# A transformer layer with attention and mixed experts: reports of slot groups, semaphores of the last gathers, and operands read from a PSUM bank

## The chip, the cores and the metric

The kernel runs on one core of one Trainium2 chip. The metric is the device time of one execution in microseconds (us). Engines are named as the profile names them: PE is TensorE's matrix multiplication and PEld its loads of weights, DVE is VectorE, ACT is ScalarE, POOL is GpSimd, SP is SyncE, which here issues most of the transfers.

## The reference

Input is x with 2 x 1024 tokens of 128 numbers. What is computed, cut to what matters here:

```
x = x + attention(layernorm(x))           # 8 heads, 4 "circuits"; not touched by the change
x = x + ffn(layernorm(x))

def ffn(h):                               # h: 2048 x 128
    s = sigmoid(h @ gate_w.T)             # 64 experts
    pick 4 of 8 expert groups, then the 8 best experts of a token by s + bias
    share = 2.5 * s[picked] / sum(s[picked])
    routed = sum over the 8 experts of share * expert(h)    # silu(h Wg') * (h Wu') Wd', width 88
    return routed + shared_expert(h)      # the same form, width 176
```

Everything is float32. The kernel computes an expert only for the tokens that chose it.

## The kernel before, in words

The tokens are worked in 16 tiles of 128, or four chunks of 512 (four tiles each). The attention part runs chunk by chunk, and at its end the router of each chunk runs. What follows is the part that the change touches.

**Slots.** Each pair of token and chosen expert gets a slot, a row of 128 numbers in DRAM (slot_rows). Slots of one expert stand together in pages of 128. Chunks 0 and 1 use the first half of the slots, chunks 2 and 3 the second; each half is 32 groups of four pages, so there are 64 groups. For each tile `pos` holds, for each token and expert, the slot's number or zero (128 x 64), and `rw` the expert's share (128 x 64). `pos8` has a token's eight slot numbers, largest first, and `rows8` the rows they mean. GpSimd scatters the normalised tokens to their slots with indirect DMAs (L99, 128 of them).

**Steps.** TensorE works through the 64 groups, one a step (s = 0 to 63). In step s it turns the slots of group s + 1 (L627, four transposes into a bank), multiplies group s by the experts' first weights (L646), turns the hidden rows of group s - 1 (L657) and multiplies those of group s - 2 by the second weights (L666). ScalarE copies the turned slots out (L438), applies silu to two halves (L447) and copies the turned hidden rows out (L453). VectorE multiplies the two halves (L512). The finished rows are copied by ScalarE (L459) or, from step 26 on, by VectorE (L518), and SyncE stores them in place of the slots (L387, `store`). The order on every engine is written out by hand. The turned slots go to banks 0 and 1 in turn from s = 8 on (`xT_bank`).

**Reports.** When the store of a group has landed, SyncE counts it in the semaphore groups_stored (`landed`, L391). In SyncE's queue, `landed(s - 3)` stands behind `store(s)`.

**Weights of a token tile.** In steps 10 to 25 VectorE makes the shares of one token tile a step (`weights_of`): it compares `pos` with the eight slot numbers (L526, 128 x 512), multiplies by `rw` (L529) and sums (L532).

**Gathers and adds.** GpSimd gathers the finished rows back, 128 indirect DMAs (L427) numbered m = 0 to 127. Thirty-two belong to one chunk, in the order k = 7 to 0 (place in `pos8`), four tiles for each k. Before each new k, GpSimd waits until as many groups are reported as the chunk's rows of that k need (`groups_due`, worked out by the kernel from the largest slot number). From m = 32 on it also waits for VectorE's add m - 32, since 32 buffers are used in turn. VectorE adds each gathered row block, times its share, to x (L543, `add_back`): two adds in each step from step 26 on, with a wait for a batch of four gathers. After the last step come the shared expert (L680 to L689, L557, L565) and the remaining adds. SyncE stores the 16 tiles of x (L408), each when its last add is done.

Of the kernel before, what the change touches and what calls it, by code (L numbers as in the profile page):

```python
# [16 lines left out]
P = 128  # L17
# [85 lines left out]
def build(nc, x_d, wqkv_d, bqkv_d, wout_d, bout_d, qw_d, phase_d, gates_d, logit_d,  # L103
# [13 lines left out]
    with ExitStack() as whole:  # L117
        def sem(name):
            return whole.enter_context(nc.semaphore(name))

        def keep(name, shape, dt=F32):
            return whole.enter_context(nc.sbuf_tensor(name, shape, dt))

        x = keep("x", [P, TILES, E])
        ident = keep("ident", [P, P])
        wall = keep("wall", [P, W_COLS])
        xn2 = keep("xn2", [P, TILES, E])
        rw = keep("rw", [P, TILES, NE])
        pos = keep("pos", [P, TILES, NE])
        pos8 = keep("pos8", [P, TILES, 8])  # L130
        rows8 = keep("rows8", [P, TILES * 8], U32)
        tile_col = keep("tile_col", [1, 2, HALVES * P], I32)
        groups_due = keep("groups_due", [1, NCHUNK, 8], U32)
        w_loaded, slots_filled = sem("w_loaded"), [sem(f"slots_filled{h}") for h in range(HALVES)]
        bank = [whole.enter_context(nc.psum_tensor(f"bank{n}", [P, 512], F32)) for n in range(8)]

        attention(nc, x_rows, wqkv_d, bqkv_d, wout_d, bout_d, qw_d, phase_d, gates_d, logit_d,
                  gw_d, gbias_d, v_d, k_d, q_d, y_d, wpack_d, slots_d, out_rows, wall, w_loaded, x, xn2, rw,
                  pos, pos8, rows8, tile_col, groups_due, slots_filled, ident, bank)


def attention(nc, x_rows, wqkv_d, bqkv_d, wout_d, bout_d, qw_d, phase_d, gates_d, logit_d,
              gw_d, gbias_d, v_d, k_d, q_d, y_d, wpack_d, slots_d, out_rows, wall, w_loaded, x, xn2, rw,
              pos, pos8, rows8, tile_col, groups_due, slots_filled, ident, bank):
    with ExitStack() as ctx:
# [9 lines left out]
        def front(*shape):  # L155
# [197 lines left out]
        back_in = [sem(f"back_in{n}") for n in range(RUN // BATCH)]  # L353
        slot_xT_ps, slot_xT_ready, up_ps, gate_ready, hid_ready, hidT_ps, hidT_ready, down_ps, slot_y_ready = (
            sem(n) for n in ("slot_xT_ps", "slot_xT_ready", "up_ps", "gate_ready", "hid_ready", "hidT_ps",
                             "hidT_ready", "down_ps", "slot_y_ready"))
        match_ready, wk_ready, added, groups_stored, stored = (
            sem(n) for n in ("match_ready", "wk_ready", "added", "groups_stored", "stored"))
# [7 lines left out]

        def xT_bank(s):
            return 0 if s < EARLY else s % 2
# [4 lines left out]
        def tiles_sync(sp):  # L373
# [22 lines left out]
            for s in range(LAST):  # L396
                if s + X_RING < LAST:
                    load(s + X_RING)
                store(s)
                if s >= RING - 1:  # L400
                    landed(s - RING + 1)
            for s in range(LAST - RING + 1, LAST):
                landed(s)
# [7 lines left out]
        def tiles_gpsimd(pool):  # L411
            pool.wait_ge(due_ready, 1)
            pool.wait_ge(r_ps, 2 * NCHUNK)
            for m in range(NCHUNK * PAIRS):
# [9 lines left out]
                if m >= RUN and m % BATCH == 0:  # L424
                    pool.wait_ge(back_in[m % RUN // BATCH], 16 * BATCH * (m // RUN))
                at_k = bass.IndirectOffsetOnAxis(ap=rows8[:, n * 8 + k:n * 8 + k + 1], axis=0)
                nc.gpsimd.indirect_dma_start(out=back[:, m % BACK, :], out_offset=None, in_=slots_d[q // 2][:, :],  # L427
                                             in_offset=at_k).then_inc(back_in[m % RUN // BATCH], 16)

        def tiles_scalar(act):  # L430
            a_ = nc.scalar

            def transposed(s, r2):
                act.wait_ge(slot_xT_ps, s + 1)
                if not isinstance(s, int) or s >= 2:
                    act.wait_ge(up_ps, 2 * s - 2)
                bk = xT_bank(s) if isinstance(s, int) else r2
                a_.activation(slot_xT[:, r2, :], bank[bk][:, :], ACT.Copy).then_inc(slot_xT_ready, 1)  # L438
# [10 lines left out]
            def hidden_transposed(s, r2):  # L449
# [3 lines left out]
                a_.activation(hidT[0:NI, r2, :], bank[6][0:NI, :], ACT.Copy).then_inc(hidT_ready, 1)  # L453

# [18 lines left out]
            def others():  # L473
# [5 lines left out]
                with act.Fori(0, TILES // STEPS) as i:  # L479
                    for k in range(STEPS):  # L480
                        s = i * STEPS + WEIGHTS_FROM + k
                        step(s, (WEIGHTS_FROM + k) % STEPS)
# [19 lines left out]
        def tiles_vector(dve):  # L502
# [18 lines left out]
            def weights_of(q, i):  # L521
                n = q * S + i
                mine, slots = pos[:, bass.ds(n, 1), :], pos8[:, bass.ds(n, 1), :].rearrange("p a k -> p (a k)")
                share = rw[:, bass.ds(n, 1), :]
                dve.wait_ge(wk_ready, n + 1)
# [8 lines left out]
            def add_back(q, half, c, waits=True):  # L534
# [3 lines left out]
                if waits and c % BATCH == 0:  # L538
                    dve.wait_ge(back_in[c // BATCH], 16 * BATCH * (2 * q + half + 1))
# [28 lines left out]
            def main():  # L568
                for s in range(IN_TAIL, WEIGHTS_FROM):
                    hidden(s, s % 2)  # L570
                v.tensor_copy(tick[:, 1:2], tick[:, 0:1]).then_inc(wk_ready, 1)
# [4 lines left out]
                dve.wait_ge(wk_ready, TILES + 1)  # L576
# [10 lines left out]
                for s in range(ADDS_FROM + 2 * RUN, LAST + 2):  # L587
# [3 lines left out]
                    for m in range(m, m + 2):  # L591
                        add_one(m)
# [15 lines left out]
        def tiles_tensor(pe):  # L608
# [10 lines left out]
            def transpose_x(s, r8):  # L619
                pe.wait_ge(slot_x_in[r8], s // X_RING * 16 + 16 if isinstance(s, int) else (s - r8) * 2 + 16)  # L620
                if isinstance(s, int) and 1 <= s <= EARLY:
                    pe.wait_ge(slot_xT_ready, s)
                elif not isinstance(s, int) or s >= 2:
                    pe.wait_ge(slot_xT_ready, s - 1)
                bk = xT_bank(s) if isinstance(s, int) else r8 % 2
                for n in range(GROUP):
                    ins = t.transpose(bank[bk][:, n * P:(n + 1) * P], slot_x[:, r8, n, :], ident[:, :])  # L627
# [236 lines left out]
        def _(pool):  # L864
# [52 lines left out]
            for n in range(0, TILES, TILES // 2):  # L917
                k = c.step(g.memset(pos[:, n:n + TILES // 2, :], 0.0))
            c.after(k)

            def blank_slots(n):
                h, a = n // BLANKS, n % BLANKS
                blank = slots_d[h].rearrange("(a p r) e -> a p (r e)", a=BLANKS, p=P)
                g.dma_start(blank[a], pos[:, :, :].rearrange("p n e -> p (n e)")).then_inc(slots_blank[h], 16)  # L924
# [1090 lines left out]
```

## Time and profile before

| what | us |
|---|---|
| timed runs, median of 3 | 533.39 (532.71 to 535.4) |
| profiled execution, first to last instruction (its span) | 531.3 |
| PE busy in it | 430.2 (81%) |
| DVE busy | 364.2 (69%) |
| POOL busy | 304.3 (57%) |
| ACT busy | 270.4 (51%) |

For the profiled execution the span is the time on record. A share of busy time is a mean over stages with different limits, so it doesn't say what ends last; the chain of waits does, and the timeline of an engine shows where it stood still. Views by line group instructions of one line of the program; "idle before" is the time in which the engine did nothing just before them.

### The profile page before, as it was taken

The page shows a single profiled execution, that of the slowest core. Times are in us where ns is not written, and L with a number is a line of the kernel's source. Part 1 is how long each engine was busy: PE and PEld are TensorE (multiplying, and loading weights), DVE is VectorE, ACT ScalarE, POOL GpSimd, SP SyncE. Part 2 cuts the span into 40 slices and gives each one's busy share as a digit, 9 for nine tenths or more (in the row PEclk, how much of TensorE's full clock was granted, in tenths as well). Part 3 has the DMA queues.
Part 4 walks back from the last instruction along what each step waited for, and adds up shares of the span by engine and source line. Part 5 has one row for each costly group of instructions (what it writes and reads, how often), then busy time and mean ns, then how long its engine had stood idle before and what let it go on. Part 6 is the DMA issues. An engine that isn't in the chain of part 4 may idle for free.

```text
span 531.3 us, 12132 instructions
## 1 busy us (share of the span) xinstructions
PE 430.2 (81%) x3688; PEld 350.7 (66%) x3689; DVE 364.2 (69%) x1008; ACT 270.4 (51%) x483; POOL 304.3 (57%) x364
## 2 busy tenths in 40 slices
PE   5494898999988894947438689999999999999930
PEld 2242845874676354837137679999999999997520
DVE  5887255686689898964954935888666666666742
ACT  5882466458635662024115457777656566663200
POOL 8830220023120077777777777877777775777774
PEclk9699589859975898667657989999999999999975
DMA  8239939858892149489582546767777776754142
GB/s 199 48 129 221 257 123 295 109 177 309 229 273 15 41 127 231 88 224 332 170 257 83 156 149 221 232 209 236 217 227 230 226 229 211 228 174 153 43 113 55
DMA packets 107996, 96.20 MB, mean 181 GB/s; under 512 B 34482, under 2 KB 82866, under 8 KB 107954
## 3 DMA queue, kind: packets, MB, share of 16 engines
q1 hardware_dynamic: 94290, 61.95, 43.7%
q0 software_dynamic: 12800, 33.57, 19.2%
q8 instruction: 23, 0.38, 0.3%
q10 hardware_dynamic: 864, 0.14, 0.2%
q14 instruction: 19, 0.16, 0.1%
HBM read 44.25 MB, written 51.38 MB: 180 GB/s over the span
## 4 chain that ended last, share of the span: by engine, by line
PE 55%; DVE 23%; DMA 9%; ACT 7%; issue 4%; SPq 1%; POOL 1%; POOLq 0%; DVEq 0%
PE bank L646 14%; PE bank L666 10%; PE bank L627 5%; PE bank L657 5%; PE bank L1753 4%; DMA yin<-y_rows 2%; PE bank L1733 2%; DMA vbd<-slot_rows,rows 2%; PE bank L1811 2%; DMA y_rows<-mix 1%; PE bank L1821 1%; DVE x L543 1%; DMA kbd<-k_strips 1%; DVE wall L1105 1%; PE bank L1795 1%
## 5 line engine op out<-in xcount | busy, mean ns | idle before, releaser
L99 POOL DMA_INDIRECT slot_rows<-xn,rows x128 | 130.9, 1023 | 70.1 <-issue 38.1
L427 POOL DMA_INDIRECT vbd<-slot_rows,rows x128 | 127.7, 997 | 43.9 <-issue 30.8
L646 PE MATMUL bank<-wall,amp 128*128 x512 | 90.9, 322 | 7.1 <-DVE sh_hid L512 4.3
L646 PEld LDWEIGHTS bank<-wall,amp 128*128 128x128 f32 x512 | 79.5, 196 | 8.5 <-issue 8.3
L924 POOL DMA_DIRECT2D slot_rows<-pos x32 | 17.4, 561 | 91.2 <-ACT wall L1530 56.9
L512 DVE TENSOR_TENSOR sh_hid<-ex,bank 128x176 f32<-128x176 f32 x128 | 42.5, 336 | 37.6 <-ACT ex L447 30.8
L666 PE MATMUL bank<-wall,amp 88*128 x512 | 67.7, 275 | 0.5 <-DVE qs L518 0.5
L666 PEld LDWEIGHTS bank<-wall,amp 88*128 88x128 f32 x512 | 62.4, 192 | 1.3 <-issue 1.2
L438 ACT ACTIVATE amp<-bank 128x512 f32<-128x512 f32 x64 | 38.1, 596 | 32.8 <-PE bank L627 32.8
L447 ACT ACTIVATE ex<-bank 128x176 f32<-128x176 f32 x128 | 40.5, 317 | 24.0 <-PE bank L646 22.8
L1753 PEld LDWEIGHTS bank<-qs,kbd 128*32 128x32 f32 x1024 | 47.0, 208 | 8.4 <-DMA kbd<-k_strips 5.4
L1753 PE MATMUL bank<-qs,kbd 128*32 128x16 f32 x1024 | 47.4, 249 | 5.6 <-DMA kbd<-k_strips 4.5
L543 DVE SCALAR_TENSOR_TENSOR x<-vbd,wk,x (+1 forms) x128 | 38.4, 344 | 15.9 <-DMA vbd<-slot_rows,rows 15.4
L518 DVE COPY qs<-bank 128x512 f32<-128x512 f32 x40 | 27.7, 691 | 28.9 <-PE bank L666 27.4
L453 ACT ACTIVATE amp<-bank 88x512 f32<-88x512 f32 x64 | 38.0, 593 | 9.9 <-PE bank L657 3.4
L627 PE MATMUL bank<-ident,kbd 128*128 128x128 f32 x256 | 40.2, 280 | 0.8 <-ACT amp L438 0.8
L1105 DVE TENSOR_TENSOR wall<-bank,wall 128x512 f32<-128x512 f32 x48 | 31.1, 686 | 14.0 <-ACT wall L1540 6.2
L657 PE MATMUL bank<-ident,sh_hid 128*88 128x128 f32 x256 | 39.3, 277 | 0.0
L627 PEld LDWEIGHTS bank<-ident,kbd 128*128 128x128 f32 x256 | 31.4, 147 | 1.2 <-issue 1.1
L657 PEld LDWEIGHTS bank<-ident,sh_hid 128*88 128x88 f32 x256 | 30.2, 124 | 2.0
L1811 PE MATMUL bank<-vbd,ex 64*32 64x128 f32 x512 | 21.8, 305 | 4.3 <-issue 4.2
L1540 ACT ACTIVATE wall<-wall,ones,gain 128x512 f32<-128x512 f32 x32 | 23.5, 800 | 1.2 <-DVE wall L1092 1.2
(273 smaller groups left out, 711.4 us busy)
## 6 DMA issues: line engine op xcount, KB each, us to landing
slot_rows<-pos POOLq DMA_DIRECT2D x32, 512.0 KB, 5.7
kbd<-slot_rows SPq DMA_DIRECT2D x64, 256.0 KB
slot_rows<-qs SPq DMA_DIRECT2D x64, 256.0 KB
wall<-in_wpack SPq DMA_DIRECT2D x22, 256.0 KB
q_strips<-wall SPq DMA_DIRECT2D x16, 256.0 KB
qs<-q_strips SPq DMA_DIRECT2D x16, 256.0 KB
k_strips<-wall SPq DMA_DIRECT2D x8, 256.0 KB, 3.5
kbd<-k_strips SPq DMA_DIRECT2D x16, 128.0 KB, 6.5
```

Of the source, the lines that this page charges most:

```text
L99: g.indirect_dma_start(out=slots_d[m // 2][:, :], out_offset=at_k, in_=xn2[:, i, :], in_offset=None)\
L427: nc.gpsimd.indirect_dma_start(out=back[:, m % BACK, :], out_offset=None, in_=slots_d[q // 2][:, :], in_offset=at_k).then_inc(back_in[m % ...
L438: a_.activation(slot_xT[:, r2, :], bank[bk][:, :], ACT.Copy).then_inc(slot_xT_ready, 1)
L447: a_.activation(gate[:, r2, 2 * b:2 * b + 2, :], src[:, :, 0:NI], ACT.Silu).then_inc(gate_ready, 1)
L453: a_.activation(hidT[0:NI, r2, :], bank[6][0:NI, :], ACT.Copy).then_inc(hidT_ready, 1)
L512: v.tensor_tensor(hid[:, r2, 2 * b:2 * b + 2, :], gate[:, r2, 2 * b:2 * b + 2, :], src[:, :, NI:2 * NI], ALU.mult).then_inc(hid_ready, 1)
L543: v.scalar_tensor_tensor(out=to, in0=row, scalar=share, in1=to, op0=ALU.mult, op1=ALU.add)\
L627: ins = t.transpose(bank[bk][:, n * P:(n + 1) * P], slot_x[:, r8, n, :], ident[:, :])
L646: ins = t.matmul(bank[bk + n // 2][:, n % 2 * 2 * NI:(n % 2 + 1) * 2 * NI], slot_xT[:, r4 % 2, n * P:(n + 1) * P], up_cols[:, :, bass.ds(a ...
L657: ins = t.transpose(bank[6][0:NI, n * P:(n + 1) * P], hid[:, r4 % 2, n, :], ident[:, :])
L666: ins = t.matmul(bank[7][:, n * E:(n + 1) * E], hidT[0:NI, r4 % 2, n * P:(n + 1) * P], wall[0:NI, bass.ds(at[n], E)], start=True, stop=True)
L1753: ins = t.matmul(bank[6][32 * n4:32 * n4 + 32, n1 * 16:n1 * 16 + 16], kbd[:, :, :, n].rearrange("p s h -> p s h"), qs[:, :, :, n], start=T ...
```

## The change

Five things are changed.

1. `landed(s - 1)` stands behind `store(s)`, where `landed(s - 3)` stood.
2. The last four gathers have a semaphore each (`last_in`), and the last four adds wait for their own one; before, they waited for the batch.
3. In the eight last rounds of steps VectorE makes three adds instead of two.
4. `pos` and `rw` become two parts of one tensor `pos_rw`. In steps 10 to 25 ScalarE copies both parts of a tile (128 x 128) into bank 1 (`places_out`, between the silu and the copy of the turned hidden rows), and VectorE reads its places and shares from there. VectorE waits for the copy, ScalarE for VectorE's reduction of the tile before. The rows of zeros that blank the slots come from the second half of `pos_rw`, 1024 numbers a partition as before.
5. So that bank 1 is free, the turned slots always go to bank 0, and TensorE's turn of group s waits for ScalarE's copy of group s - 1, where it waited for that of s - 2.

```
-        rw = keep("rw", [P, TILES, NE])
-        pos = keep("pos", [P, TILES, NE])
+        pos_rw = keep("pos_rw", [P, TILES, 2, NE])
+        pos, rw = pos_rw[:, :, 0, :], pos_rw[:, :, 1, :]
...
+        last_in = [sem(f"last_in{n}") for n in range(BATCH)]
...
-        def xT_bank(s):
-            return 0 if s < EARLY else s % 2
...
                 store(s)
-                if s >= RING - 1:
-                    landed(s - RING + 1)
-            for s in range(LAST - RING + 1, LAST):
-                landed(s)
+                if s >= 1:
+                    landed(s - 1)
+            landed(LAST - 1)
...
+                here = last_in[m % BATCH] if m >= NCHUNK * PAIRS - BATCH else back_in[m % RUN // BATCH]
                 nc.gpsimd.indirect_dma_start(out=back[:, m % BACK, :], out_offset=None, in_=slots_d[q // 2][:, :],
-                                             in_offset=at_k).then_inc(back_in[m % RUN // BATCH], 16)
+                                             in_offset=at_k).then_inc(here, 16)
...
-                bk = xT_bank(s) if isinstance(s, int) else r2
-                a_.activation(slot_xT[:, r2, :], bank[bk][:, :], ACT.Copy).then_inc(slot_xT_ready, 1)
+                a_.activation(slot_xT[:, r2, :], bank[0][:, :], ACT.Copy).then_inc(slot_xT_ready, 1)
...
+            def places_out(n):
+                act.wait_ge(wk_ready, n + 2)
+                tile = pos_rw[:, bass.ds(n, 1), :, :].rearrange("p a k e -> p (a k e)")
+                a_.activation(bank[1][:, 0:2 * NE], tile, ACT.Copy).then_inc(places_moved, 1)
...
                         s = i * STEPS + WEIGHTS_FROM + k
-                        step(s, (WEIGHTS_FROM + k) % STEPS)
+                        r4 = (WEIGHTS_FROM + k) % STEPS
+                        transposed(s + 1, (r4 + 1) % 2)
+                        silu(s, r4 % 2)
+                        places_out(i * STEPS + k)
+                        hidden_transposed(s - 1, (r4 - 1) % 2)
...
-                mine, slots = pos[:, bass.ds(n, 1), :], pos8[:, bass.ds(n, 1), :].rearrange("p a k -> p (a k)")
-                share = rw[:, bass.ds(n, 1), :]
-                dve.wait_ge(wk_ready, n + 1)
+                mine, share = (bank[1][:, a:a + NE].unsqueeze(1) for a in (0, NE))
+                slots = pos8[:, bass.ds(n, 1), :].rearrange("p a k -> p (a k)")
+                dve.wait_ge(wk_ready, n + 2)
+                dve.wait_ge(places_moved, n + 1)
...
-                if waits and c % BATCH == 0:
+                if isinstance(m, int) and m >= NCHUNK * PAIRS - BATCH:
+                    dve.wait_ge(last_in[m % BATCH], 16)
+                elif c % BATCH == 0:
                     dve.wait_ge(back_in[c // BATCH], 16 * BATCH * (2 * q + half + 1))
...
-                    for m in range(m, m + 2):
+                    for m in range(m, m + 3):
                         add_one(m)
...
-                if isinstance(s, int) and 1 <= s <= EARLY:
+                if not isinstance(s, int) or s >= 1:
                     pe.wait_ge(slot_xT_ready, s)
-                elif not isinstance(s, int) or s >= 2:
-                    pe.wait_ge(slot_xT_ready, s - 1)
-                bk = xT_bank(s) if isinstance(s, int) else r8 % 2
                 for n in range(GROUP):
-                    ins = t.transpose(bank[bk][:, n * P:(n + 1) * P], slot_x[:, r8, n, :], ident[:, :])
+                    ins = t.transpose(bank[0][:, n * P:(n + 1) * P], slot_x[:, r8, n, :], ident[:, :])
...
-            for n in range(0, TILES, TILES // 2):
-                k = c.step(g.memset(pos[:, n:n + TILES // 2, :], 0.0))
+            for n in range(HT, TILES, HT // 2):
+                k = c.step(g.memset(pos_rw[:, n:n + HT // 2, :, :].rearrange("p n k e -> p (n k e)"), 0.0))
```

## Rows read from the trace of the kernel before

**Rows 1.** The chain of waits, its end: start us, us, what.

```profile
524.93 2.53 DMA vbd<-slot_rows,rows
```

**Rows 2.** The timeline of GpSimd, around its stalls: start us, us, engine, line, [idle before].

```profile
438.57 0.95 POOL L427 DMA_INDIRECT vbd<-slot_rows,rows  x1 [1.01 <-DVE x L543]
...
447.76 0.95 POOL L427 DMA_INDIRECT vbd<-slot_rows,rows  x1 [4.46 <-DVE x L543]
```

**Rows 3.** Groups by line, GpSimd, from 374 to 466, then 449 to 526.

```profile
L427 POOL DMA_INDIRECT vbd<-slot_rows,rows x70 | 67.3, 961 | 26.2 <-issue 18.0 <-DVE x L543 7.6 <-SPq L391 0.3
...
L427 POOL DMA_INDIRECT vbd<-slot_rows,rows x59 | 59.2, 1003 | 18.0 <-issue 12.5 <-DVE x L543 4.9 <-SPq L391 0.3
```

**Rows 4.** Single lines, windows to 448.2, 447.7, 437.6, then whole: count, ns, first and last start.

```profile
L427 POOL DMA_INDIRECT vbd<-slot_rows,rows x69: 946/952/1408, 354.6 to 447.8; - x69
...
L543 DVE SCALAR_TENSOR_TENSOR x<-vbd,wk,x x50: 339/344/352, 375.2 to 446.7; - x50
...
L387 SPq DMA_DIRECT2D slot_rows<-qs x46: 319/320/320, 293.3 to 437.4; - x46
...
L387 SPq DMA_DIRECT2D slot_rows<-qs x64: 319/320/320, 293.3 to 489.0; - x64
...
L391 SPq EVENT_SEMAPHORE  x64: 17/17/17, 308.6 to 491.4; - x64
```

**Rows 5.** The timeline of SyncE's queue, two of its stores, two steps apart.

```profile
440.35 0.32 SPq L387 DMA_DIRECT2D slot_rows<-qs  x1
...
446.28 0.32 SPq L387 DMA_DIRECT2D slot_rows<-qs  x1
```

**Rows 6.** The timeline of VectorE in one of steps 10 to 25.

```profile
340.32 0.72 DVE L512 TENSOR_TENSOR sh_hid<-ex,bank 128x176 f32<-128x176 f32 x2
340.96 0.68 DVE L526 TENSOR_TENSOR mix<-pos 128x512 f32 x1
...
343.20 0.80 DVE L512 TENSOR_TENSOR sh_hid<-ex,bank 128x176 f32<-128x176 f32 x2
```

**Rows 7.** GpSimd in the same steps: timeline, then groups by line from 326 to 372.

```profile
336.86 0.97 POOL L99 DMA_INDIRECT slot_rows<-xn,rows  x1 [0.30 <-issue]
338.13 1.47 POOL L99 DMA_INDIRECT slot_rows<-xn,rows  x1 [0.30 <-issue]
...
L99 POOL DMA_INDIRECT slot_rows<-xn,rows x20 | 23.2, 1161 | 6.1 <-issue 5.8 <-SPq L391 0.3
L427 POOL DMA_INDIRECT vbd<-slot_rows,rows x13 | 14.6, 1125 | 4.0 <-issue 4.0
```

**Rows 8.** The timelines of ScalarE and TensorE in the same steps.

```profile
340.35 0.32 ACT L447 ACTIVATE ex<-bank 128x176 f32<-128x176 f32 x1 [0.20 <-PE bank L646]
340.79 0.59 ACT L453 ACTIVATE amp<-bank 88x512 f32<-88x512 f32 x1
341.85 0.60 ACT L459 ACTIVATE qs<-bank 128x512 f32<-128x512 f32 x1 [0.47 <-PE bank L666]
342.35 0.59 ACT L438 ACTIVATE amp<-bank 128x512 f32<-128x512 f32 x1
...
341.48 0.60 PE L627 MATMUL bank<-ident,kbd 128*128 128x128 f32 x4
...
343.12 0.60 PE L657 MATMUL bank<-ident,sh_hid 128*88 128x128 f32 x4
```

**Rows 9.** Groups by line, the whole span: a VectorE product with one operand in a bank.

```profile
L1105 DVE TENSOR_TENSOR wall<-bank,wall 128x512 f32<-128x512 f32 x48 | 31.1, 686 | 14.0 <-ACT wall L1540 6.2 <-PE bank L1741 3.4 <-DMA q_strips<-wall 2.1
```

**Rows 10.** The timelines of VectorE, GpSimd and SyncE near the end.

```profile
490.02 3.23 DVE L543 SCALAR_TENSOR_TENSOR x<-vbd,wk,x 128x128 f32<-128x128 f32 x12
490.67 3.42 POOL L427 DMA_INDIRECT vbd<-slot_rows,rows  x1 [0.30 <-DVE x L543]
...
527.55 1.14 DVE L543 SCALAR_TENSOR_TENSOR x<-vbd,wk,x 128x128 f32<-128x128 f32 x4 [3.89 <-DMA vbd<-slot_rows,rows]
527.93 1.76 SPq L408 DMA_DIRECT2D out<-x  x4
```

More of the change, by code:

```diff
@@ L137, in build @@
         attention(nc, x_rows, wqkv_d, bqkv_d, wout_d, bout_d, qw_d, phase_d, gates_d, logit_d,
-                  gw_d, gbias_d, v_d, k_d, q_d, y_d, wpack_d, slots_d, out_rows, wall, w_loaded, x, xn2, rw,
+                  gw_d, gbias_d, v_d, k_d, q_d, y_d, wpack_d, slots_d, out_rows, wall, w_loaded, x, xn2, pos_rw, rw,
                   pos, pos8, rows8, tile_col, groups_due, slots_filled, ident, bank)
 def attention(nc, x_rows, wqkv_d, bqkv_d, wout_d, bout_d, qw_d, phase_d, gates_d, logit_d,
-              gw_d, gbias_d, v_d, k_d, q_d, y_d, wpack_d, slots_d, out_rows, wall, w_loaded, x, xn2, rw,
+              gw_d, gbias_d, v_d, k_d, q_d, y_d, wpack_d, slots_d, out_rows, wall, w_loaded, x, xn2, pos_rw, rw,
               pos, pos8, rows8, tile_col, groups_due, slots_filled, ident, bank):
@@ L356, in attention @@
                              "hidT_ready", "down_ps", "slot_y_ready"))
-        match_ready, wk_ready, added, groups_stored, stored = (
-            sem(n) for n in ("match_ready", "wk_ready", "added", "groups_stored", "stored"))
+        match_ready, wk_ready, places_moved, added, groups_stored, stored = (
+            sem(n) for n in ("match_ready", "wk_ready", "places_moved", "added", "groups_stored", "stored"))
         PAIRS = S * 8
@@ L532, in weights_of, with add_back @@
                 v.tensor_reduce(to, match, AX.X, ALU.add).then_inc(wk_ready, 1)
-            def add_back(q, half, c, waits=True):
+            def add_back(q, half, c):
                 i, k = c % S, 7 - c // S
@@ L570, in main @@
                     hidden(s, s % 2)
-                v.tensor_copy(tick[:, 1:2], tick[:, 0:1]).then_inc(wk_ready, 1)
+                v.tensor_copy(tick[:, 1:2], tick[:, 0:1]).then_inc(wk_ready, 2)
                 with dve.Fori(0, TILES // STEPS) as q:
@@ L575, in main @@
                         weights_of(q, k)
-                dve.wait_ge(wk_ready, TILES + 1)
+                dve.wait_ge(wk_ready, TILES + 2)
                 v.tensor_copy(tick[:, 1:2], tick[:, 0:1]).then_inc(added, S)
@@ L923, in blank_slots @@
                 blank = slots_d[h].rearrange("(a p r) e -> a p (r e)", a=BLANKS, p=P)
-                g.dma_start(blank[a], pos[:, :, :].rearrange("p n e -> p (n e)")).then_inc(slots_blank[h], 16)
+                g.dma_start(blank[a], pos_rw[:, HT:TILES, :, :].rearrange("p n k e -> p (n k e)"))\
+                    .then_inc(slots_blank[h], 16)
             c.link(g.memset(ones[:, :], 1.0))
```

## The prediction

> **What bounds the kernel now.** I began with the chain of waits and read it from its end. Its last long link is the landing of a gather, 2.53 us [rows 1], and ahead of it gathers and adds take turns: the kernel ends on GpSimd's 128 gathers, not on TensorE. Number them m = 0 to 127, four for each of a token's eight places (k = 7 down to 0), 32 for each chunk of 512 tokens. The timeline of GpSimd then shows where that line of gathers stands still: 0.71 us more than its usual 0.30 before the start at 438.57, and 4.16 us more before 447.76 [rows 2]. The latter is the 69th gather, m = 68 [rows 4]. The third view, groups of instructions by line, gives the rest: 59 gathers after m = 68 with 59.2 us busy and 18.0 us between them, 77.2 us in all, almost without a pause [rows 3]. A quiet gather is 0.95 us [rows 2], and the 18.0 us are 0.305 for each: 1.256 us from start to start. 59 x 1.256 is 74.1 us, so 3.1 us of the 77.2 are delays, and 2.47 of them are one gather of 3.42 us [rows 10]. So the end is: start of m = 68, plus 77.2 us, plus the landing and adds of m = 127.
>
> What holds m = 68? The view names an add of VectorE as the last thing that came, but the wait for adds asks for 37 adds (m - 31) and the fiftieth had begun at 446.7 [rows 4]. The other wait is for groups of slots reported by SyncE. Which count each place waits for follows from the routing of these inputs, worked out with the reference's router and the kernel's rule for places: chunk 2 waits for 43, 46, 46, 48, 50, 50, 50, 51 groups (k = 7 to 0), chunk 3 for 53, 54, 55, 56, 57, 57, 57, 58; chunks 0 and 1 for 11 to 26. m = 64 needs 43 groups and m = 68 needs 46. Before, group g is reported behind the store of step g + 2 (steps from 0). The 46th store is that of step 45, at 437.4 [rows 4], and m = 64 starts 1.2 us after it; the store of step 48 is at 446.28 and m = 68 starts 1.5 us after it [rows 2, 5]. Both stalls are the report.
>
> **The change, part by part.** The sum is made against the profiled execution, whose span is 531.3 us; the median of the timed runs is 533.39, 2.1 us more, and I keep that distance.
>
> *Groups reported sooner.* The report of a group moves from behind the store three steps later to behind the next store: two steps, 446.28 - 440.35 = 5.93 us, so 2.97 a step [rows 5]. Nothing is added on SyncE's queue, only the order changes; behind the earlier wait stand the load eight steps ahead and the next store, which has its own step to spare. The wait costs something only if a store takes over 3.3 us to land; the last group's report shows a landing: the last store issues at 489.0 and its report is at 491.4 [rows 4]. So 46 groups are known behind the store of step 46, at 440.35 [rows 5], and with the 1.2 us of m = 64, m = 68 can start at 441.55 and not at 447.76: **-6.2 us**. (With 1.5 it is 441.85; the range takes it in.)
>
> Is GpSimd there by then? It had ended m = 63 at 437.56 (438.57 less 1.01) [rows 2]. Four gathers of 1.256 from 437.87 bring m = 68 to 442.9, 1.35 too late. But the third part of the change makes GpSimd earlier by some 6 us (below): m = 64 is then held by its own report, at 437.4 - 5.93 + 1.2 = 432.7, and m = 68 could start from 437.7 on. So the report decides, and of the 6 us only 1.35 count. What is late next? A report for g groups comes at 441.55 + 2.97 (g - 46): 48 at 447.5, 50 at 453.4, 53 at 462.3, 58 at 477.2. GpSimd gets to these places (m = 76, 80, 96, 124) at 451.6, 456.6, 476.7 and 511.9. No gate is met again. The wait for adds: two a step make the fiftieth of 446.7 the 62nd at 464.5; GpSimd is at m = 86 then and needs 55.
>
> *Three adds a step, from step 58 on.* Each step has its adds in one burst. The burst of twelve adds at 490.02 (3.23 us) is what stretched the gather of 490.67 to 3.42 us [rows 10]; with 24 adds done in the eight last steps, where 16 were, four are left of it. That gives back 2.47. For the longer bursts I take 0.3 back: where two adds are made in each step, a gather's mean is 961 against 0.95, 0.01 us [rows 3]. The bounds are nothing and, if each of eight bursts cost as much as VectorE's comparison and product of 128x512 do (0.50 at most) [rows 7], 4.0 us. **-2.2 us.** The 0.26 us of an added instruction fall into VectorE's idle time in its step and, if not, onto TensorE's last steps: at worst 2.1 us in eight steps, and the last report wanted, for 58 groups, has 34 us to spare (477.2 against 511.9).
>
> *The last four gathers' own semaphores.* The four last adds wait for one batch today: 1.14 us of adds from 527.55, four stores from 527.93 to 529.69, 0.44 us apart [rows 10]. With a semaphore for each, three adds and stores are done while the last gather flies. The last store then starts where the first one does now, 0.38 us after the adds begin, not 3 x 0.44 later: **-1.3 us**. Unchanged: the landing, 2.53 us after the last issue [rows 1], and the store's own.
>
> *Places and shares from a bank.* In 16 steps VectorE compares and multiplies 128x512 with two operands from SBUF, 0.68 us for the comparison [rows 6], and a scatter that meets the two takes up to 1.47 us, where the one before it, next to a reduction and to products that read a bank, took 0.97 [rows 7]. Sum: 20 scatters at 1161 ns and 13 gathers at 1125 [rows 7] are 20 x 0.19 + 13 x 0.17 = 6.1 us over the quiet ones. With the operand in a bank I let all of this go; the worst is that none goes, which costs the 1.35 above.
>
> The price is paid by ScalarE: one copy of 128x128 into bank 1 a step. No row shows ScalarE writing a bank. Its copies into SBUF bound it: a quarter of 0.59 us (512 columns) is 0.15, and if columns cost nothing it is the 0.59 itself [rows 8]. The line through 0.32 at 176 columns, the nearest row, and 0.59 at 512 gives 0.28 at 128; I take that. It stands between the silu, which ends at 340.67, and the copy of the transposed hidden rows, and ScalarE's next instruction waits 0.47 us for TensorE in this step [rows 8]; that hides it. VectorE's comparison can start once it is over: 340.67 + 0.12 of issue + 0.28 = 341.07 against 340.96 today [rows 6, 8]. This 0.11 to 0.16 is covered because the pair of products before it takes 0.72 to 0.80 where its two instructions, 0.26 apart, need 0.60 [rows 6]. What if the cover is gone? VectorE is late by up to 0.16 a step, 2.6 in 16 steps, and TensorE turns a step's products only in the next one: those that end at 341.04 are read at 343.12 [rows 6, 8], 2.1 us. I cost it at nothing. Reading a bank takes VectorE as long as SBUF does: a product of 128x512 with one operand in a bank has 686 ns, the comparison 0.68 [rows 6, 9]. The Trainium skill, "VectorE: DVE Perf Modes", section on the TRN2 errata, has a fixed term of 120 cycles for a bank source and 58 for SBUF; that would be an estimated 0.13 us for both instructions, and a sum of 523.7 + 16 x 0.13 = 525.8 if nothing hid it. The trace does not bear it out, so it is part of the second rival below and has a small share of its chance.
>
> *One bank for all turned slots.* TensorE's turn of slots now waits until ScalarE has copied the turn before. That copy ends at 342.94, and the next turn comes at 341.48 + 2.97 = 344.45 [rows 8]: 1.5 us of cover, less than 0.3 of it used by the new copy. Zero. The blank rows and memsets keep their sizes.
>
> Sum: -6.2 - 2.2 - 1.3 = -9.7. Span 531.3 - 9.7 = 521.6, and 533.39 - 9.7 = **523.7 us**.
>
> **The rivals.**
> *The stall is not the report.* If adds hold m = 68, as the view says, 6.2 us stay: 529.9. Against it: 50 adds begun where 37 are wanted.
> *GpSimd comes late, or VectorE becomes the bound of the 16 steps.* Operands in a bank free nothing: 523.7 + 1.35 = 525.1. Or ScalarE's copy has its upper price, 0.31 more a step, 5.0 us in 16 steps less the 2.1 in hand: 526.6. For it: VectorE has hardly any idle time there [rows 6]. Against: the nearest row gives 0.28.
> *Bursts of three.* Each of eight bursts costs a gather 0.38, as the pairs do (6.1 us over 16 pairs) [rows 7]: 3.0 in place of 0.3, 526.4. For it, the twelve adds that did so. Against, the mean of 961 next to bursts of two. The Trainium skill, "SBUF — State Buffer", section "SBUF: two separate sides", says that a VectorE instruction with two SBUF inputs and a GpSimd one that reads SBUF shut each other out for the whole instruction; by that rule, three adds in a row are no better than one long instruction, and the trace agrees for the twelve (3.42), not for the twos.
> *Slower: the one turning bank.* If ScalarE's copy came 2 us later than now in each step, past the 1.5 of cover, TensorE would wait 0.5 a step; from step 8 to 45 that moves the 46th group's report by 19 us: 542.7. It decides from 0.26 us a step on (9.7 over 38 steps). Against: ScalarE waits for TensorE in each of these steps, not the reverse [rows 8].
>
> **How the numbers follow.** Forecast 0.73; late GpSimd or VectorE bound 0.10; bursts 0.08; stall not the report 0.05; slower 0.04. A measurement of this kernel tells about 0.5% (2.7 us) from no change. All cases but the last two are faster by more than that, and the fourth, at 529.9, just so in half its cases: faster 0.91, same 0.05, slower 0.04. The range reaches down to 521.5 (bursts without cost, timed runs from 532.71 to 535.4 before) and up to 527.5, which takes in the second and third rival.
>
> **What would show it.** Right: GpSimd without a pause over 0.5 us from m = 69 on; m = 68 at 441 to 442; scatters and gathers from 326 to 372 at 0.97 and 0.95; no gather over 1.5 us near the end; the last four adds 1.25 us apart; the last store some 0.4 us behind the last landing. Wrong: m = 68 held until 447 (the first rival); TensorE's steps longer than 2.97 us, with waits at the turn of slots on ScalarE (the slower rival) or in the 16 steps alone (VectorE bound); gathers from 466 to 490 with a mean well over 1 us (bursts).

## The result, and the profile after

The changed kernel takes 525.6 us (median of four runs, 521.92 to 526.32), the kernel before 533.05 beside it: a ratio of 0.984, interval 0.9805 to 0.9875 (the two medians alone give 0.986). Two later sets of runs of the same two programs gave 0.9821 (0.9728 to 0.9914) and 0.9807 (0.9765 to 0.9849). Forecast were 523.7 against 533.39, which is 0.982. The profiled execution took 525.32 us with a span of 523.3, where the sum had 521.6. Two things are to be told apart here: what the change did came out to a tenth of a microsecond, and 1.6 us came from somewhere else.

The timeline of GpSimd around the stalls, to be read against [rows 2] (start us, us, engine and line, [idle before]). The gather after the longest pause is m = 68 again:

```profile
434.27 0.95 POOL L425 DMA_INDIRECT vbd<-slot_rows,rows  x1 [1.32 <-DVE x L552]
...
443.16 0.95 POOL L425 DMA_INDIRECT vbd<-slot_rows,rows  x1 [4.17 <-DVE x L552]
444.42 0.95 POOL L425 DMA_INDIRECT vbd<-slot_rows,rows  x1 [0.30 <-issue]
```

SyncE's stores in the same stretch, against [rows 5]; the second is that of step 46:

```profile
439.01 0.32 SPq L385 DMA_DIRECT2D slot_rows<-qs  x1
441.98 0.32 SPq L385 DMA_DIRECT2D slot_rows<-qs  x1
```

A pause of 4.17 us is still there, hardly shorter than the 4.46 of before, and that is the trap of this view: the idle time says how early GpSimd came, not what the change gave. What counts is the distance from the store to m = 68: from 441.98 to 443.16, 1.19 us unrounded, where it was 7.41 (447.76 - 440.35). GpSimd now comes almost as much sooner, so it waits almost as long as before.

Groups of instructions on GpSimd, on VectorE and on ScalarE: the 59 gathers after m = 68 (against [rows 3]), scatters and gathers beside the 16 steps (against [rows 7]), VectorE's two instructions with an operand in bank 1, and ScalarE's new copy (line, engine, operation, count, busy us, mean ns, idle before):

```profile
L425 POOL DMA_INDIRECT vbd<-slot_rows,rows x59 | 57.0, 966 | 18.0 <-issue 11.9 <-DVE x L552 5.2 <-DMA vbd<-slot_rows,rows 0.6
L99 POOL DMA_INDIRECT slot_rows<-xn,rows x20 | 19.3, 966 | 6.1 <-issue 5.8 <-SPq L389 0.3
L425 POOL DMA_INDIRECT vbd<-slot_rows,rows x17 | 16.2, 955 | 5.2 <-issue 4.9 <-SPq L389 0.3
L533 DVE TENSOR_TENSOR mix<-bank,pos 128x512 f32<-128x512 f32 x16 | 11.1, 692 | 0.1
L536 DVE TENSOR_TENSOR mix<-mix,bank 128x512 f32<-128x512 f32 x16 | 11.0, 687 | 0.5
L455 ACT ACTIVATE bank<-pos_rw 128x128 f32 x16 | 4.4, 276 | 0.0
```

The end, against [rows 1] and [rows 10]: the landing of m = 127 from the chain of waits, then the last adds of VectorE and the four stores of SyncE from the timeline:

```profile
518.16 2.69 DMA vbd<-slot_rows,rows
518.26 0.35 DVE L552 SCALAR_TENSOR_TENSOR x<-vbd,wk,x 128x128 f32<-128x128 f32 x1 [0.85 <-DMA vbd<-slot_rows,rows]
519.67 0.35 DVE L552 SCALAR_TENSOR_TENSOR x<-vbd,wk,x 128x128 f32<-128x128 f32 x1 [1.07 <-DMA vbd<-slot_rows,rows]
520.95 0.35 DVE L552 SCALAR_TENSOR_TENSOR x<-vbd,wk,x 128x128 f32<-128x128 f32 x1 [0.92 <-DMA vbd<-slot_rows,rows]
517.43 4.23 SPq L405 DMA_DIRECT2D out<-x  x4
```

Each of these last adds follows its own gather, 1.3 to 1.4 us apart, and the four stores are spread over 4.23 us, not packed into 1.76.

From these rows, three distances carry the whole comparison of the two traces:

| us, profiled execution | before | after | difference | forecast |
|---|---|---|---|---|
| store of step 46 to start of m = 68 | 7.41 | 1.19 | -6.22 | -6.2 |
| start of m = 68 to start of m = 127 | 77.17 | 75.00 | -2.17 | -2.2 |
| start of m = 127 to the end | 6.36 | 5.09 | -1.27 | -1.3 |
| sum | | | -9.66 | -9.7 |
| start to the store of step 46 | 440.35 | 441.98 | +1.63 | 0 |
| span | 531.3 | 523.3 | -8.0 | -9.7 |

### The profile page after: what moved, and what is told of

The parts are those of the page before. It is cut to its first block, busy times and chain, and to the rows that moved or that the text cites. A ratio compares the mean times of both kernels' runs of the same rounds, so it can differ in the third digit from the quotient of the medians.

```text
span 523.3 us, 12141 instructions
## 1 busy us (share of the span) xinstructions
PE 427.1 (82%) x3688; PEld 349.4 (67%) x3689; DVE 366.7 (70%) x1008; ACT 271.2 (52%) x499; POOL 294.4 (56%) x364
## 4 chain that ended last, share of the span: by engine, by line
PE 59%; DVE 19%; DMA 10%; ACT 6%; issue 3%; SPq 2%; POOL 0%; ACTq 0%; DVEq 0%
PE bank L652 14%; PE bank L672 10%; PE bank L1760 6%; PE bank L633 5%; PE bank L663 5%; DMA kbd<-k_strips 3%; DMA yin<-y_rows 2%; DMA y_rows<-mix 2%; PE bank L1744 2%; PE bank L1838 2%; PE bank L1745 2%; PE bank L1747 2%; PE bank L1828 2%; PE bank L1748 1%; DMA q_strips<-wall 1%
## 5 line engine op out<-in xcount | busy, mean ns | idle before, releaser
L99 POOL DMA_INDIRECT slot_rows<-xn,rows x128 | 125.3, 979 | 74.2 <-issue 39.8
L425 POOL DMA_INDIRECT vbd<-slot_rows,rows x128 | 122.9, 960 | 43.9 <-issue 29.3
L930 POOL DMA_DIRECT2D slot_rows<-pos_rw x32 | 17.5, 552 | 90.2 <-ACT wall L1537 56.7
L1818 PE MATMUL bank<-vbd,ex 64*32 64x128 f32 x512 | 20.2, 287 | 4.3 <-issue 4.2
```

The source lines that it names most:

```text
L99: g.indirect_dma_start(out=slots_d[m // 2][:, :], out_offset=at_k, in_=xn2[:, i, :], in_offset=None)\
```

## The experiments

The time of the whole kernel moves by up to two per cent from run to run (517.16 to 527.47 us for the changed kernel in one set), so each experiment is read in its trace, by the distances of the table. This table has them all, in us; A is the start to the store of step 46, B from there to m = 68, C from m = 68 to m = 127, D from m = 127 to the end. Its last columns hold the ratio to the kernel before, timed on the same chip, and the ratio that B, C and D alone would give, 1 and the change of their sum from 90.94 (before) over 533.

```
run           A       B      C      D      measured (interval)       by B+C+D
before        440.35  7.41   77.17  6.36   -                         -
after         441.98  1.19   75.00  5.09   0.984  (0.9805-0.9875)    0.982
again         433.92  1.19   75.02  4.96   0.9821 (0.9728-0.9914)    0.982
again2        438.84  1.19   75.02  4.95   0.9807 (0.9765-0.9849)    0.982
report_only   443.37  2.62   76.92  6.31   0.9841 (0.9751-0.993)     0.990
report_late   437.01  7.41   74.99  4.98   0.9936 (0.9884-0.9989)    0.993
sbuf          440.58  2.44   75.01  4.99   0.9808 (0.9719-0.9898)    0.984
two_adds      437.33  1.19   77.07  5.03   0.989  (0.985-0.993)      0.986
one_batch     439.70  1.19   75.00  6.25   0.9861 (0.9822-0.99)      0.984
bank_only     439.50  7.40   77.11  6.29   1.0019 (0.9986-1.0051)    1.000
at_landing    473.68  0.38   75.69  5.03   1.0423 (1.0385-1.0461)    -
store_first   439.76  0.38   75.31  5.02   0.9823 (0.9777-0.9868)    0.981
burst8        438.52  1.19   76.43  5.06   one run                   0.985
burst14       441.17  1.19   77.75  4.97   one run                   0.987
```

**The same kernel again.** No edit.

> The changed kernel once more. Theory: the attention part and the first steps end where its transfers happen to land, so the store of step 46, at 440.35 us before and 441.97 in the changed kernel's first profile, falls anywhere from 438 to 443, while what comes after repeats: m = 68 starts 1.2 us after that store, 75.0 us lie between m = 68 and m = 127, and 5.1 us between m = 127 and the end. Rival: the new layout or the new waits slow the part before the gathers, and that store comes at 441.5 or later again, in every kernel that has them. Time: 522 to 526.

Measured: B, C and D repeat within 0.2 us; A is 433.92, eight below the first run and below the 438 to 443 that were expected. A third run (below) has 438.84, the kernel before 440.35, and the one with the report alone 443.37. So A is no work of the change, and the rival of a slower start falls. All of the spread lies ahead of step 10: from VectorE's first product of hidden rows in step 10 to the store of step 46 it is 114.87 us in every trace, the kernel before included, except in the run with the report at the landing (below). Part of the spread is TensorE's clock. Two windows of 4 us of each of the two traces of the same program, moved by the 8 us that A differs by (window, us, busy us of PE, PEld, DVE, ACT and POOL, granted clock, share of the DMA engines, GB/s); first the changed kernel's first run:

```profile
307.10:311.10 4.00, 2.71 (x21) 2.19 (x20) 3.29 (x16) 1.82 (x4) 3.09 (x4) 1.00 0.35 128
311.10:315.10 4.00, 3.69 (x15) 3.30 (x16) 0.78 (x5) 1.08 (x3) 3.08 (x4) 0.62 0.56 173
```

and the run again:

```profile
299.10:303.10 4.00, 2.73 (x20) 2.57 (x20) 3.65 (x20) 1.23 (x3) 3.09 (x4) 1.00 0.59 180
303.10:307.10 4.00, 2.66 (x18) 2.01 (x18) 1.65 (x10) 1.51 (x3) 3.09 (x4) 1.00 0.54 180
```

In the second window of the first run TensorE had a mean clock of 0.62, so it was at its lower level, 1.2 GHz, for most of it, and 15 matmuls kept it busy for 3.69 us; in the other run it stayed at 2.4 GHz, and 18 took 2.66. In the window before it had been as busy in the one as in the other (2.71 and 2.73 of 4 us). From VectorE's first product of hidden rows to the first one of step 10 it is 40.07 us in the first run (mean clock 0.91) and 37.77 in the other (0.95); of these 2.30 us, 1.63 are time in which TensorE is busy (33.26 against 31.63). What makes the clock differ is open. The rest of the spread, 287.04 against 281.28 for that first product, lies ahead of the steps, and no run takes it apart.

**The report alone.** The kernel before, with the one edit that the largest term rests on:

```
-                if s >= RING - 1:
-                    landed(s - RING + 1)
-            for s in range(LAST - RING + 1, LAST):
-                landed(s)
+                if s >= 1:
+                    landed(s - 1)
+            landed(LAST - 1)
```

> The kernel before with the sooner report alone. Theory: GpSimd is still slowed by VectorE's pairs with two operands in SBUF, comes to m = 68 at 442.9 (if the store of step 46 is at 440.35; 2.5 us after it), 1.35 later than the report allows; the burst of twelve adds and the common wait for four stay: 4.9 us faster than before, 528.2. Rival: the stall is made by the wait for adds, and m = 68 still starts 7.4 us after that store: no gain, 533.

Measured, the store of step 46 on SyncE and m = 68 on GpSimd:

```profile
443.37 0.32 SPq L387 DMA_DIRECT2D slot_rows<-qs  x1
```

```profile
444.73 0.96 POOL L426 DMA_INDIRECT vbd<-slot_rows,rows  x1 [0.30 <-issue]
445.99 0.95 POOL L426 DMA_INDIRECT vbd<-slot_rows,rows  x1 [0.30 <-issue]
```

The pause is gone, and m = 68 starts 2.62 us behind the store: no report and no add holds it any more, GpSimd itself is late. C and D stay within 0.25 us of before. The report alone is worth 4.8 of the 6.2.

**Everything but the report.** The changed kernel with the old place of the report, the inverse of the edit above.

> The changed kernel with the report back behind the store three steps later. Theory: m = 68 starts 7.1 to 7.4 us after the store of step 46, everything behind it as in the changed kernel (75.0 and 5.1 us): 6.2 us slower than the changed kernel, 531.8. Rival (gathers not slowed in the 16 steps are what frees GpSimd): at most 1.4 slower, 527.

Measured, the same store and m = 68:

```profile
437.01 0.32 SPq L385 DMA_DIRECT2D slot_rows<-qs  x1
```

```profile
444.41 0.95 POOL L426 DMA_INDIRECT vbd<-slot_rows,rows  x1 [4.46 <-DVE x L553]
```

7.41 us behind the store, to the hundredth what it was before, and with the same add of VectorE named as releaser. So the add that the view names isn't the one that decides; the report is, and the first rival (adds hold m = 68) falls.

**Operands from SBUF.** The changed kernel without ScalarE's copy:

```
-                        places_out(i * STEPS + k)
...
-                mine, share = (bank[1][:, a:a + NE].unsqueeze(1) for a in (0, NE))
+                mine, share = pos[:, bass.ds(n, 1), :], rw[:, bass.ds(n, 1), :]
...
-                dve.wait_ge(places_moved, n + 1)
```

> The changed kernel, but VectorE reads places and shares from SBUF again and ScalarE copies nothing; the one turning bank stays. Theory: scatters and gathers of the 16 steps at 1.16 and 1.12 us again, 6.1 us more in all, of which the wait for the report swallows all but 1.35: m = 68 starts 2.5 us after the store of step 46, 1.4 us slower than the changed kernel, 527.0. Rival 1: all 6.1 us count, 531.7. Rival 2: none counts, 525.6.

Measured, GpSimd's groups beside the 16 steps and its m = 68, and VectorE's comparison from SBUF:

```profile
L99 POOL DMA_INDIRECT slot_rows<-xn,rows x20 | 23.1, 1153 | 6.1 <-issue 5.5 <-SPq L389 0.6
443.03 0.95 POOL L425 DMA_INDIRECT vbd<-slot_rows,rows  x1 [0.30 <-issue]
L531 DVE TENSOR_TENSOR mix<-pos_rw,pos 128x512 f32 x16 | 11.1, 691 | 0.0
```

The scatters are back at 1153 ns, and m = 68 starts 2.44 us behind the store instead of 1.19: the bank is worth 1.25 us, for 1.35 forecast. (The timed ratio, 0.9808, has too wide an interval to show that much.) VectorE's instruction takes 691 ns from SBUF and 692 from the bank.

**The bank alone.** The changed kernel with the old report, two adds a step and one batch for the last gathers.

> The changed kernel with the report, the adds and the last semaphores as before: only the operands from the bank and the one turning bank are left of the change. Theory: scatters and gathers of the 16 steps are quiet (0.97 and 0.95 us), GpSimd is 6 us earlier at m = 64, and all of it is lost in the wait for the report: m = 68 starts 7.4 us behind the store of step 46 as before, 77.2 us follow to m = 127 and 6.4 to the end: 533, no gain. Rival: the six microseconds reach the end, 527.

Measured, m = 64 and m = 68:

```profile
437.72 0.95 POOL L426 DMA_INDIRECT vbd<-slot_rows,rows  x1 [7.26 <-DVE x L551]
446.90 0.95 POOL L426 DMA_INDIRECT vbd<-slot_rows,rows  x1 [4.45 <-DVE x L551]
```

GpSimd is 6.25 us earlier at m = 64 (7.26 us of waiting for 1.01 in [rows 2]) and all of it is lost in that wait: 1.0019, no difference. The largest saving of engine time in the change gives nothing by itself; behind the earlier report it gives 1.25.

**Two adds a step, and one batch at the end.** Two kernels, each the changed one with one edit undone: `range(m, m + 2)` for `range(m, m + 3)` in the first, and back_in in place of last_in in the second.

> The changed kernel with two adds in each of the last eight rounds, so that the burst of twelve adds behind the last step returns. Theory: the burst shuts GpSimd out, one gather near the end takes 2.5 to 3.5 us where the changed kernel's longest there is 1.09, and from m = 68 to m = 127 it is 76.6 to 77.5 us, not 75.0: 2.2 us slower than the changed kernel. Rival (the long gather was made by something else near the end of the steps): 75.0 again, or 74.8, since bursts of two cost less than bursts of three.

> The changed kernel with the last four gathers on their common semaphore again. Theory: from the start of m = 127 to the end 6.3 to 6.4 us, where the changed kernel has 5.0 to 5.1; all before as in it; 1.3 us slower. Rival: the stores of the last four tiles share the transfer engines anyway, and the last one lands no sooner with semaphores of their own: 5.1 us again.

Measured with two adds, the burst behind the last step and the gather that met it:

```profile
487.00 3.23 DVE L552 SCALAR_TENSOR_TENSOR x<-vbd,wk,x 128x128 f32<-128x128 f32 x12
```

```profile
487.65 3.43 POOL L425 DMA_INDIRECT vbd<-slot_rows,rows  x1 [0.31 <-DVE x L552]
```

C is 77.07, 2.07 more. With one batch, D is 6.25, 1.29 more than in the run again, and the stores are packed as before:

```profile
518.40 1.14 DVE L550 SCALAR_TENSOR_TENSOR x<-vbd,wk,x 128x128 f32<-128x128 f32 x4 [3.79 <-DMA vbd<-slot_rows,rows]
518.78 1.76 SPq L405 DMA_DIRECT2D out<-x  x4
```

Neither edit moves the other's distance.

**How long a burst shuts GpSimd out.** In the changed kernel's trace a burst of seven adds, late in the tail, cost its gather next to nothing (VectorE, then GpSimd):

```profile
510.88 1.92 DVE L552 SCALAR_TENSOR_TENSOR x<-vbd,wk,x 128x128 f32<-128x128 f32 x7
511.83 1.00 POOL L425 DMA_INDIRECT vbd<-slot_rows,rows  x1 [0.30 <-DVE x L552]
```

That doesn't fit a price that grows with the burst. The burst of seven is not the one behind the last step, though the first expectation below takes it for that: in the changed kernel, which makes 24 adds in the eight rounds before, that one has four (491.92, 1.13 us), as forecast. Two more kernels leave 8 and 14 adds for the burst behind the last step:

```
-                    for m in range(m, m + 3):
+                    for m in range(m, m + 2 + s % 2):         # first kernel
+                    for m in range(m, m + 2 - (s % 4 == 3)):  # second kernel
```

> The changed kernel with the list of token adds emptied faster: a round of the last gathers takes two adds, every second round three (20 adds over the sixteen rounds of the list, not 16 as now), so that VectorE's last burst behind the last step is 8 adds long where three adds a round left 7 in the trace read and two left 12. Open is what lets twelve adds stretch one gather to 3.4 us while seven left it at 1.00. Theory, VectorE's adds shut GpSimd's gathers out for as long as a burst lasts: eight adds of 0.263 and 0.08 on top last 2.2 us, the gather that meets them is stretched to 2.2 to 2.6, and the stretch from the gather of m = 68 to that of m = 127 takes 76.2 to 76.7 us. Rival, only a burst that outlasts the gather's own beginning by far does it, as the seven adds suggest: no gather above 1.2 us and 75.0 to 75.2 us for the stretch.

> The changed kernel with the list emptied slower: two adds a round, one in every fourth, so that the last burst is 14 adds long. Theory, adds shut the gathers out for as long as the burst lasts: 14 x 0.263 and 0.08 are 3.8 us, the gather that meets it takes 3.9 to 4.0 and the stretch from m = 68 to m = 127 77.4 to 77.8 us. Rival, the price is a fixed one of a gather that is caught once, whatever the burst's length: 3.4 us as behind twelve adds, and 77.1.

Measured behind eight adds:

```profile
488.46 2.17 DVE L552 SCALAR_TENSOR_TENSOR x<-vbd,wk,x 128x128 f32<-128x128 f32 x8
```

```profile
488.84 2.64 POOL L425 DMA_INDIRECT vbd<-slot_rows,rows  x1 [0.30 <-DVE x L552]
```

and behind fourteen:

```profile
490.84 3.75 DVE L552 SCALAR_TENSOR_TENSOR x<-vbd,wk,x 128x128 f32<-128x128 f32 x14
```

```profile
491.48 3.95 POOL L425 DMA_INDIRECT vbd<-slot_rows,rows  x1 [0.30 <-DVE x L552]
```

The gather ends 0.85 and 0.84 us behind the burst's end (488.46 + 2.17 = 490.63, and 488.84 + 2.64 = 491.48), as behind the twelve adds above (0.85). So the price of the burst behind the last step does grow with its length (the gather takes 2.64, 3.43 and 3.95 us behind 8, 12 and 14 adds), and the rival of each run falls. The 2.64 lies just above the 2.2 to 2.6 expected. What of the seven? What tells the gathers apart is how many adds of the burst start after them. Over all fourteen traces, 45 gathers start inside a burst with two to five adds still to come (37 with two, seven with three, one with five), and none took over 0.13 us more than the quiet 0.95; six start with six to eleven to come, and each waited out the burst. The gather at 511.83 had three to come. The limit between five and six rests on one gather on each side: one of 0.97 us in a tail burst of seven and one of 2.64 in the burst of eight behind the last step, each begun 0.4 to 0.5 us into its burst. All six that waited met the burst behind the last step, so the limit may as well be another condition that goes with it; this is open, as no burst was made to start at a chosen distance from a gather.

**One step sooner still.** If two steps gave 6.2 us, would waiting for a store's own landing give the last bit? The changed kernel with

```
-                if s >= 1:
-                    landed(s - 1)
-            landed(LAST - 1)
+                landed(s)
```

> The changed kernel with the report of a group straight behind its own store, so that SyncE waits for the landing (2.0 to 3.0 us in the profile before, 2.3 at the median) and not for the next store. Theory: the report comes 2.4 us after the store and not 3.33, m = 68 starts 0.2 to 0.5 us behind the store of step 46 and not 1.19; 0.8 us faster than the changed kernel. Rival: landings over 2.6 us hold back the next store and the loads queued behind it, stores drift apart beyond 2.97 us, and it is up to 2 us slower.

Measured: 0.38 us in B, as wanted, and 23 us more than the kernel before, so 31 more than the changed one. SyncE's waits (line, what for, us in total, times, longest), two turns of its timeline, and the median from issue to landing of the stores in the table of transfers:

```profile
SPq L389 <- DMA slot_rows<-qs: 173.9, 64, 3.8
380.94 0.32 SPq L381 DMA_DIRECT2D kbd<-slot_rows  x1
381.31 0.43 SPq L385 DMA_DIRECT2D slot_rows<-qs  x1
384.62 0.32 SPq L381 DMA_DIRECT2D kbd<-slot_rows  x1
384.98 0.43 SPq L385 DMA_DIRECT2D slot_rows<-qs  x1
slot_rows<-qs SPq DMA_DIRECT2D x64, 256.0 KB, 3.3
```

In the changed kernel the last of these rows reads 2.3; there a load goes out 2.53 us ahead of a store (380.15 and 382.68). Here it is issued 0.37 us ahead of the store, and the store lands 3.3 us after its issue. Load, store and landing make a turn of 3.68 us, longer than TensorE's 2.97, so SyncE sets the step. The last eight stores have no load ahead of them any more, and they are reported a median of 2.4 us after their issue. What was expected of this run was far off: that the wait would push the load against the store, and that the landing would grow by it, was in neither theory. The Trainium skill, "DMA: Bandwidth & Descriptors", section "Queues, rings and completion order", says that each transfer engine takes the descriptors of an issuing engine's row in ring order, and that a semaphore's increment comes in only after the earlier writes of that transfer engine. This run agrees with it (3.3 us behind a load), and so does the next (2.39 us ahead of it).

**The store ahead of the load.** The same wait, but the store stands first in SyncE's turn.

> The report of a group behind its own store again, but with the load for eight steps ahead between the two, so that the store is queued ahead of the load as in the changed kernel. In the run with the report at the landing, the load stood right ahead of the store, stores took 3.3 us to land (median) instead of 2.4, and SyncE's turn of load, store and landing became 3.7 us, longer than TensorE's 2.97: 29 us lost. Theory: it was that order; here stores land in 2.4 us again, stores stay 2.97 us apart, the report comes 2.4 us behind the store and not 3.33, m = 68 starts 0.2 to 0.5 us behind the store of step 46: 0.8 us faster than the changed kernel. Rival: a wait for a landing in SyncE's queue costs turns whatever the order, stores are over 3.1 us apart and the kernel is some 10 us slower or more.

> The changed kernel a third time. Expected: m = 68 starts 1.19 us behind the store of step 46, 75.0 us to m = 127, 5.0 us from there to the end; that store anywhere from 434 to 443, with the part before the steps; 522 to 526, 1.3 to 2.0% faster than before.

Measured, two turns of SyncE, and m = 68:

```profile
436.80 0.32 SPq L385 DMA_DIRECT2D slot_rows<-qs  x1
437.17 0.43 SPq L381 DMA_DIRECT2D kbd<-slot_rows  x1
439.76 0.32 SPq L385 DMA_DIRECT2D slot_rows<-qs  x1
```

```profile
440.14 0.95 POOL L423 DMA_INDIRECT vbd<-slot_rows,rows  x1 [3.64 <-DVE x L550]
```

Stores are reported 2.39 us after their issue (median), the turn is at its median TensorE's 2.96 to 2.97 again, and m = 68 starts 0.38 us behind the store of step 46. Seven reports take 3.1 to 3.5 us; there the next store comes up to 0.6 us late, and the one after it makes that up. Of the 0.81 us that B gains, C takes 0.29 back, in gathers that take longer (57.3 us for 59 of them, 57.0 in the third run of the changed kernel). The timed ratio is 0.9823, and 0.9807 for the changed kernel in the same set of runs: the two can't be told apart, and no run here beats the changed kernel for certain.

## Why the prediction came out as it did, and where it missed

*The stall is the report.* Borne out from both sides: with the report alone the pause is gone, and with all but the report it is the old 7.41 us. The routing count (46 groups for m = 68) was what made this readable: wherever m = 68 waited, the view named an add, though the report held it.

*GpSimd's arrival.* The term of 1.35 us for a late GpSimd measured 1.25 (from SBUF) and 1.43 (report alone), and the 6 us freed by the bank measured 6.25 at m = 64, where under the old report all of it is waited away. No gate behind m = 68 stops GpSimd again: the 59 gathers have the same 18.0 us between them as before.

*Bank operands.* Scatters went from 1161 to 966 ns and gathers from 1125 to 955, the quiet values. ScalarE's copy takes 276 ns, for 0.28 drawn as a line between two of its copies to SBUF. VectorE's two instructions have 692 and 687 ns, for 688 and 693 from SBUF before, so the step that reading a bank costs the same holds. The second rival (VectorE as the bound of the 16 steps) would have made the steps longer, and it falls: from step 10 to the store of step 46 it is 114.87 us in the kernel before, in the changed one and with operands from SBUF.

*Three adds a step.* -2.17 for -2.2, with the 0.3 of loss that was put in: the longest gather from m = 68 on is 1.09 us, and in the stretch from 466 to 490 the mean is 965 ns. The third rival, 0.38 a burst, falls. The reason given for that rival is half right, though. The Trainium skill, "SBUF — State Buffer", section "SBUF: two separate sides", has VectorE's instruction with two SBUF inputs keep out a GpSimd one that reads SBUF for the length of the instruction. The traces fit that in the 45 cases with two to five adds to come (0.13 us at most, less than one add), and go beyond it in the six with more: there the gather is kept out for the whole burst.

*The last four semaphores.* -1.27 in the first run and -1.40 and -1.42 in the two again, for -1.3; with one batch instead, 1.29 is lost again.

*One turning bank.* Costed at nothing, and nothing is seen: stores are 2.97 us apart before and after, and the 114.87 us above are the same with one bank and with two. No run changed this edit alone.

*What missed.* The sum was put onto one execution's own time, "span 531.3 - 9.7 = 521.6", as if all that comes ahead of the store of step 46 were a fixed number. The store came 1.63 us later in the profiled run, which is the whole distance between 521.6 and 523.3 but for some hundredths, and the run again shows that it can as well come 6.4 us earlier. For this reason m = 68 started at 443.16, not at the 441 to 442 given as a sign; the other signs came as listed, but for the last adds, 1.2 to 1.4 us apart for 1.25. The store was late already at the first product of hidden rows (287.04 for 285.31), before any of the steps. The new layout of `pos` and `rw` stands ahead of that point too, but it isn't the cause: the three traces of the changed kernel have 281.28 to 287.04 there, and the report alone, in the old layout, 288.44. The forecast of 523.7 lies 1.9 us under the first median and 0.6 over the last one (523.13), which is within that spread; how much of the 1.9 comes from it in the timed runs isn't shown. What the range had for such a shift was little more than the spread of the three timed runs; it held the result by what was laid in for other things, the cost of bursts and of VectorE, and to that extent by luck. The chances have a slip: with half of the 0.05 for the first rival counted as faster, as the text says, they add up to 0.935 and not 0.91.

## What to carry to other kernels

When a wait has several conditions, count from the program which value each needs; the releaser in a view is the last to come by its record and may be harmless. Of a freed engine, only the part behind the next gate counts: here 6.25 us freed were worth 0 by themselves and 1.25 behind an earlier report. Before waiting for a transfer at once, put it ahead of its neighbour in the queue: the order of load and store decided between 31 us lost and none.

## What the runs showed of the hardware that was not expected

- One program, three profiled runs: the same steps began 5.75 us apart, and in one of them TensorE had 0.62 of its clock over 4 us where another run had 1.00, though it had been as busy in the 4 us before (2.71 and 2.73).
- A store of 256 KB landed in 2.4 us, and in 3.3 behind a load of 256 KB issued 0.37 us ahead of it from the same engine.
- The six gathers that started with at least six adds of two SBUF operands still to come waited for the last of them and ended 0.84 us behind it; the 45 with two to five to come lost 0.13 us at most.
